# Rounding in a quantised FFN: from the int16 conversion to a chain of compares

**Profiler page.** The page is one execution under the profiler, slowest core; times in us unless marked ns, Lnnn a source line. Parts: engine busy times, 40 slices in busy tenths (PEclk is TensorE's granted clock), DMA queues, the critical chain, the costliest instruction groups (busy, mean ns, idle before and its releaser), DMA issues.

```text
span 12282.6 us, 66833 instructions; the slowest of 8 cores (12251.7 to 12282.6 us)
## 1 busy us (share of the span) xinstructions
PE 6304.0 (51%) x13061; PEld 1328.2 (11%) x13162; DVE 4575.4 (37%) x6067; ACT 2048.1 (17%) x3048; POOL 249.2 (2%) x456
## 2 busy tenths in 40 slices
PE   4445446778668576775522222322300266665656
PEld 0111111111111111111100000000000011111111
DVE  0221221211212332322279369369469423232323
ACT  1221221001001011010133033033133110101010
POOL 0000000000000000000000000000000000000000
PEclk9999999999999655656555555555555556565656
DMA  2101104555411222213200110100100112121212
GB/s 53 23 18 37 24 17 119 148 129 147 111 40 48 83 60 71 80 50 92 56 17 17 33 28 17 35 26 17 28 16 0 25 45 85 45 84 46 84 47 83
DMA packets 322410, 671.05 MB, mean 55 GB/s; under 512 B 40988, under 2 KB 68284, under 8 KB 316924
## 3 DMA queue, kind: packets, MB, share of 16 engines
q1 hardware_dynamic: 245648, 478.80, 12.7%
q0 software_dynamic: 68352, 156.23, 7.9%
q10 hardware_dynamic: 8044, 31.74, 0.8%
HBM read 759.65 MB, written 63.19 MB: 67 GB/s over the span
## 4 chain that ended last, share of the span: by engine, by line
PE 43%; DVE 26%; DMA 12%; issue 10%; DVEq 5%; ACT 4%; ACTq 0%; SPq 0%; POOLq 0%
PE pb L151 34%; DVE mbhsl L151 10%; PE pb L153 8%; DVEq L149 5%; DVE mbzsl L153 2%; DVE mbdA L151 2%; DMA mbwops<-Wout_t 1%; DVE mbsptmp L151 1%; DMA mbzsl<-z_hbm 1%; DMA qw<-fd_t 1%; DMA ml_x2s<-x_hbm 1%; DVE mbdtf L153 1%; DVE f1macc L151 1%; DVE f2macc L151 1%; DMA f2xs<-x_hbm 1%
## 5 line engine op out<-in xcount | busy, mean ns | idle before, releaser
L151 DVE TENSOR_TENSOR_SCAN mbhsl<-mbdA,mbhlast,mbzsl 128x512 bf16<-128x512 bf16 x960 | 1232.0, 1283 | 83.9 <-ACT mbdA L153 7.8
L151 PE MATMUL pb<-mbxln,mbwpan 128*128 128x512 bf16 x872 | 527.5, 605 | 1384.6 <-ACT mbxcr L153 1015.8
L151 PE MATMUL pb<-mbdtf,mbwops 128*128 128x512 bf16 x471 | 285.6, 606 | 1072.0 <-DVE mbdtf L153 873.6
L151 ACT ACTIVATE mbdA<-mbdtf,A_sb 128x512 bf16<-128x512 bf16 x960 | 692.6, 722 | 409.7 <-DVE mbdtf L153 340.6
L151 PE MATMUL pb<-f1xq,f1wq 128*128 128x512 f16 x896 | 546.7, 610 | 158.7 <-DVE f1xq L153 97.1
L151 PE MATMUL pb<-f2xq,f2wq 128*128 128x512 f16 x896 | 546.7, 610 | 157.6 <-DVE f2xq L153 96.0
L151 PE MATMUL pb<-f1xq,f1wu 128*128 128x512 f16 x896 | 546.9, 610 | 61.6
L151 PE MATMUL pb<-f2xq,f2wu 128*128 128x512 f16 x896 | 546.9, 610 | 61.6
L151 PE MATMUL pb<-ml_min,ml_dpan 128*128 128x512 bf16 x660 | 400.9, 607 | 65.3 <-issue 9.2
L151 PE MATMUL pb<-ml_nmb,ml_mpan 128*128 128x512 bf16 x602 | 367.3, 610 | 95.1 <-DVE ml_nmb L153 48.3
L153 PE MATMUL pb<-f2y,f2wd 128*128 128x512 f16 x1024 | 295.2, 415 | 216.8 <-DVE f2y L153 137.4
(11 more groups left out here) (327 smaller groups left out, 6904.7 us busy)
## 6 DMA issues: line engine op xcount, KB each, us to landing
f1wd<-wqd_hbm SPq DMA_DIRECT2D x256, 256.0 KB, 2.8
f2wd<-wqd_hbm SPq DMA_DIRECT2D x256, 256.0 KB, 2.9
qw<-fg_t SPq DMA_DIRECT2D x32, 1024.0 KB, 6.5
qw<-fu_t SPq DMA_DIRECT2D x32, 1024.0 KB, 5.9
qw<-fd_t SPq DMA_DIRECT2D x64, 512.0 KB, 4.7
f1wq<-wqg_hbm SPq DMA_DIRECT2D x128, 256.0 KB, 2.6
f1wu<-wqu_hbm SPq DMA_DIRECT2D x128, 256.0 KB, 2.6
mbwpan<-Win_t POOLq DMA_DIRECT2D x128, 256.0 KB, 4.0
```

The costliest lines, as they stand in the source:

```text
L151: getattr(eng, it[1])(*it[2], **it[3])
```

**Timings so far.**

- median of 3 runs: 12291.14 us (12283.28 to 12291.29)
- profiled execution: 12284.19 us; span of the slowest core 12282.6 us
- busy: TensorE, VectorE, ScalarE: 6304.0, 4575.4, 2048.1 us (51%, 37%, 17%)
- chain that ended last: TensorE, VectorE, DMA, issue: 43%, 26%, 12%, 10%
- a weight panel's three VectorE passes (128 x 2048, 48 panels): 1.283, 1.227 and 0.694 us
- granted TensorE clock of core 6, 10281 to 10350 us (first half of a down projection): 0.83

**Reference program.**

```python
def _weight_quant(w):
    scale = 1.0 / jnp.clip(jnp.mean(jnp.abs(w)), 1e-05)
    return jnp.clip(jnp.round(w * scale), -1.0, 1.0) / scale      # value
def _act_quant(x):
    scale = 127.0 / jnp.clip(jnp.max(jnp.abs(x), axis=-1, keepdims=True), 1e-05)
    return jnp.clip(jnp.round(x * scale), -128.0, 127.0) / scale  # value
def _bitlinear(x, w):
    return jnp.einsum('bsi,oi->bso', _act_quant(x), _weight_quant(w))
# HIDDEN = 1024, INNER = 4096
gate = jax.nn.silu(_bitlinear(x, w_gate)); up = _bitlinear(x, w_up)
return _bitlinear(gate * up, w_down)

x = x + attn_and_mlp(layernorm(x))
x = x + ffn(layernorm(x))
x = x + mamba(layernorm(x))
x = x + ffn(layernorm(x))
```

**Modification.** The rounding by a large constant and an int16 tile is replaced. For the weights the product is kept in float32, and the ternary value is the difference of two comparisons, with 0.5 and with -0.5. For the activations a new function, emit_round, still rounds to the nearest integer with the constant, takes the difference to the unrounded value, and then strips binary digits, one per level, by a comparison and an addition, with 4 levels for the input and 5 for the hidden values. Every instruction of it signals a semaphore. The tiles gs, ysb and macc serve as scratch.

```diff
+def emit_round(P, y_ap, y_nm, ri_ap, ri_nm, t1, t1n, t2, t2n, out_ap, out_nm,
+               levels, extra_reads=()):
+    base = float(2 ** (levels - 1))
+    P.e("vector", "tensor_scalar", t1, y_ap, MAGIC, None, ALU.add,
+        reads=(y_nm,), writes=(t1n,), tok=True)
+    P.e("vector", "tensor_scalar", ri_ap, t1, MAGIC, None, ALU.subtract,
+        reads=(t1n,), writes=(ri_nm,), tok=True)
+    P.e("vector", "scalar_tensor_tensor", t2, ri_ap, -1.0, y_ap,
+        ALU.mult, ALU.add, reads=(ri_nm, y_nm), writes=(t2n,), tok=True)
+    P.e("vector", "tensor_scalar", t2, t2, base + 0.5, None, ALU.add,
+        reads=(t2n,), writes=(t2n,), tok=True)
+    k = base
+    for _ in range(levels):
+        P.e("vector", "tensor_scalar", t1, t2, k, -k, ALU.is_ge, ALU.mult,
+            reads=(t2n,), writes=(t1n,), tok=True)
+        P.e("vector", "tensor_tensor", t2, t2, t1, ALU.add,
+            reads=(t2n, t1n), writes=(t2n,), tok=True)
+        k /= 2
+    P.e("vector", "scalar_tensor_tensor", t1, t2, -1.0, y_ap,
+        ALU.mult, ALU.add, reads=(t2n, y_nm), writes=(t1n,), tok=True)
+    P.e("vector", "tensor_scalar", out_ap, t1, 0.5, None, ALU.add,
+        reads=(t1n,) + tuple(extra_reads), writes=(out_nm,), tok=True)
...
-        wqi16 = [sb(f"wqi16{i}", [128, 16, 128], I16) for i in range(2)]
-        qdmy = [sb(f"qdmy{i}", [128, 16, 128], F16) for i in range(2)]
+        qmod = [sb(f"qmod{i}", [128, 16, 128], F32) for i in range(2)]
+        qdmy = qmod
...
-                P.e("vector", "tensor_scalar", v, v, c.betaS[:, bcol:bcol + 1],
-                    MAGIC, ALU.mult, ALU.add,
-                    reads=(bn, "betaS"), writes=(bn,), tok=True)
-                P.e("vector", "tensor_scalar", qi, v, MAGIC, None, ALU.subtract,
-                    reads=(bn, "betaS"), writes=(qin,), tok=True)
-                P.e("vector", "tensor_scalar", q, qi, 1.0, -1.0, ALU.min,
-                    ALU.max, reads=(qin,), writes=(qn,), tok=True)
+                P.e("vector", "tensor_scalar", md, v, c.betaS[:, bcol:bcol + 1],
+                    None, ALU.mult,
+                    reads=(bn, "betaS"), writes=(mdn,), tok=True)
+                P.e("vector", "tensor_scalar", q, md, 0.5, None, ALU.is_gt,
+                    reads=(mdn,), writes=(qn,), tok=True)
+                P.e("vector", "tensor_scalar", v, md, -0.5, None, ALU.is_lt,
+                    reads=(mdn,), writes=(bn,), tok=True)
+                P.e("vector", "tensor_tensor", q, q, v, ALU.subtract,
+                    reads=(qn, bn), writes=(qn,), tok=True)
...
             for i in range(DT):
                 P.e("vector", "tensor_tensor", macc[:], xl16[:, i, :], rqb[:],
-                    ALU.mult, reads=(nb("xl16"), nb("rqb")), writes=(nb("macc"),))
-                P.e("vector", "tensor_scalar", macc[:], macc[:], MAGIC, None,
-                    ALU.add, reads=(nb("macc"),), writes=(nb("macc"),))
-                P.e("vector", "tensor_scalar", xqi[:], macc[:], MAGIC, None,
-                    ALU.subtract, reads=(nb("macc"),), writes=(nb("xqi"),))
-                P.e("vector", "tensor_copy", xq16[:, i, :], xqi[:],
-                    reads=(nb("xqi"), nb("rqb"), nb("macc")),
-                    writes=(nb("xq16"),), tok=(i == DT - 1))
+                    ALU.mult, reads=(nb("xl16"), nb("rqb")), writes=(nb("macc"),),
+                    tok=True)
+                emit_round(P, macc[:], nb("macc"), xqi[:], nb("xqi"),
+                           gs[:], nb("gs"), ysb[:], nb("ysb"),
+                           xq16[:, i, :], nb("xq16"), levels=4,
+                           extra_reads=(nb("rqb"),))
...
             def yquant(i):
                 P.e("vector", "tensor_tensor", ymacc[:], y16[:, i, :], yrb[:],
                     ALU.mult, reads=(nb("y16"), nb("yrb")),
-                    writes=(nb("ymacc"),))
-                P.e("vector", "tensor_scalar", macc[:], ymacc[:], MAGIC, None,
-                    ALU.add, reads=(nb("ymacc"),), writes=(nb("macc"),))
-                P.e("vector", "tensor_scalar", yqi[:], macc[:], MAGIC, None,
-                    ALU.subtract, reads=(nb("macc"),), writes=(nb("yqi"),))
-                P.e("vector", "tensor_copy", yq16[:, i, :], yqi[:],
-                    reads=(nb("yqi"), nb("yrb"), nb("ymacc"), nb("macc")),
-                    writes=(nb("y16"),), tok=True)
+                    writes=(nb("ymacc"),), tok=True)
+                emit_round(P, ymacc[:], nb("ymacc"), yqi[:], nb("yqi"),
+                           gs[:], nb("gs"), macc[:], nb("macc"),
+                           yq16[:, i, :], nb("y16"), levels=5,
+                           extra_reads=(nb("yrb"),))
```

More of the change, by code:

```diff
@@ L853, in emit @@
                     accum_out=acc[jp][:, j:j + 1],
-                    reads=(bn,), writes=(an, f"qdmy{j % 2}"), tok=True)
+                    reads=(bn,), writes=(an, f"qmod{j % 2}"), tok=True)
             return emit
@@ L885, in emit @@
                 v = buf[:].rearrange("p k m -> p (k m)")
-                qi = wqi16[j % 2][:].rearrange("p k m -> p (k m)")
-                qin = f"wqi16{j % 2}"
+                md = qmod[j % 2][:].rearrange("p k m -> p (k m)")
+                mdn = f"qmod{j % 2}"
                 q = wq16[j % 2][:].rearrange("p k m -> p (k m)")
                 qn = f"wq16{j % 2}"
-                P.e("vector", "tensor_scalar", v, v, c.betaS[:, bcol:bcol + 1],
-                    MAGIC, ALU.mult, ALU.add,
-                    reads=(bn, "betaS"), writes=(bn,), tok=True)
-                P.e("vector", "tensor_scalar", qi, v, MAGIC, None, ALU.subtract,
-                    reads=(bn, "betaS"), writes=(qin,), tok=True)
-                P.e("vector", "tensor_scalar", q, qi, 1.0, -1.0, ALU.min,
-                    ALU.max, reads=(qin,), writes=(qn,), tok=True)
+                P.e("vector", "tensor_scalar", md, v, c.betaS[:, bcol:bcol + 1],
[7 more added lines that the diff above has]
+                    reads=(qn, bn), writes=(qn,), tok=True)
                 if ispan:
@@ L940, in phase_ffn @@
         xqi = sb("xqi", [128, TS], I16)
+        yqi = sb("yqi", [128, TS], I16)
         xq16 = sb("xq16", [128, DT, TS], F16)
@@ L954, in phase_ffn @@
         ysb = sb("ysb", [128, TS], F32)
-        yqi = sb("yqi", [128, TS], I16)
         yq16 = y16
```

**Outcome.** Run time went up by 22.6%.

The changed kernel takes 15068.29 us (median of 8 runs, 15060.21 to 15078.57) against 12284.87 us (8 runs): 1.2265 times as long, 95% interval 1.2251 to 1.2278, or 2783 us more. It was predicted at 14,990 us.

A forecast was written before the change was run, and what follows sets the result against it. The prediction took VectorE's serial rounding of hidden and input blocks, on the path ahead of TensorE's matmuls, as the bound. 12291 + 2208 (hidden) + 478 (input) + 20 (weight panels) gave about 14,997 us; it predicted 14,990, between 14,850 and 15,200.

The forecast's parts named there:

- VectorE sets the pace of the half: First half of the down projection: rounding takes 10.7 us per hidden block, adding 276 us per slice, 2208 us in all.
- The two microseconds that the forecast took as TensorE's need: Down projection: TensorE needs two microseconds per hidden block, far below VectorE's 10.7 us.
- The price of an instruction goes by its form: Rounding chains: width and operand kind set each instruction's time, 0.425 to 0.692 us, plus a 0.09 us gap.
- The feared case: Digit loop: comparisons run at 0.692 us, 0.265 us more in each of 1536, adding some 400 us.
- The input blocks are ahead of the first gate matmul and hide nothing: Before the gate matmuls: eight input blocks take 77 us against 17.4, 60 us more per slice, 478 us in all.
- The weight panels cost little: Weight rounding: a fourth pass adds 140 us of VectorE work over 48 panels beside matmuls, 20 us on the path.
- The work does not hide in VectorE's idle time: Both FFN stages: hiding in VectorE's idle 63% would leave about 12,300 us; given almost nothing, 0.005 faster, 0.005 the same.
- The sum: Whole kernel: 12291 + 2208 + 478 + 20, about 14,997 us; 14,990 us predicted, 0.99 slower.

**Why the prediction was right.**

The main cause of the 2783 us is the length of the dependent VectorE chain by which a hidden block is rounded, in the half of the down projection where TensorE takes the blocks one by one. It went from 4 to 17 instructions, a block from about 2 to 10.69 us, and the half from 64 to 68 us to 347 us in each of eight slices: 2245 us in the trace, and 2238 us when this part was changed alone. With the ten instructions of the digit loop taken out again, a block took 4.19 us and 1679 of the 2238 us came back.

- **VectorE sets the pace of the half.** Right. TensorE's four matmuls took 1.9 us of each 10.7. VectorE had set the pace before the change too: there the four took 1.03 us of every 1.89 and TensorE then waited 0.86 us for the next block. The two microseconds that the forecast took as TensorE's need were thus VectorE's own pace; nothing hung on it, since 10.7 is far above either. The forecast was 276 us more per slice; it was 281 on average, because about 5 us follow the last block where 2 were allowed, and because the slice from which the time before was read was among the slowest of the eight (67.9 us, their mean is 66.4).
- **The price of an instruction goes by its form, taken from rows of the kernel before.** Right. The comparisons ran at 0.427 us, the float32 additions at 0.692, both scalar_tensor_tensors at 0.692 and 0.693, and the gap was 0.094 us where 0.09 was taken. The feared case, comparisons at 0.692, did not occur.
- **The input blocks are ahead of the first gate matmul and hide nothing.** Right: 478 us were forecast, the trace shows 474, and with the input blocks changed alone the kernel took 485 us more.
- **The weight panels cost little.** Right in kind, too small in size: 20 us were counted on the path, without a working, and 55 (37 to 79) were measured with the weights changed alone. The 2.8 us more per panel were rightly judged to lie beside matmuls. What was missed is the order of two queues. On VectorE's queue the MLP's products stand behind a panel's passes and behind its wait for a load: TensorE waited 47 us for these products where it had waited 14. On SyncE's queue the load of the next panel, and at a slice's end the load of the next slice's input, stand behind the store of the panel before, which waits for the panel's last pass, now 2.7 us later: TensorE waited 138 us for the next slices' statistics where it had waited 115. This is read from the traces; no run changed the order of a queue.
- **The work does not hide in VectorE's idle time.** Right: VectorE was busy only 47% of the changed kernel's span, and yet the loss is whole, since TensorE has nothing else ready in these stretches.
- **The sum.** 14,990 us were forecast and 15068.29 measured, 78 us more. About 37 of them are the hidden halves and 35 the panels, both forecast too small; no large error was balanced by another.

Two other explanations were tried. The first is a slower TensorE: a hidden block's four matmuls took 1.88 us where they had taken 1.03. But without the digit loop they took 1.89 us too, and the half still fell from 347 to 137 us. Only behind the last block of a half is there no rounding left to cover them, which is 0.85 us per half as an estimate from the two times. The second is the semaphore signal on every instruction: with 14 of the 17 signals of a hidden block and 12 of the 15 of an input block taken away, the kernel took 14998.82 us, 1.2188 times its kernel before instead of 1.2265. That is 95 us, uncertain by about 30, and 78 us by the traces. The Trainium skill (VectorE: DVE Perf Modes, Rules for kernel authors) advises to save operations rather than semaphores; 1679 us for ten instructions a block against 78 to 95 us for up to fourteen signals agrees with it.

**What to carry to other kernels.**

Before putting a longer elementwise formula into a loop, look whether the next engine takes its blocks one by one: if it does, count the dependent instructions, price each by a row of the same form and width, add the gap, and compare with the time that the consumer needs per block. An engine's idle share of the whole span, 63% for VectorE here, says nothing on that. For work interleaved with another stage, the busy time added is not the cost, but it is not free either: look at what stands behind it in the same queue, and at what stands behind its store in the queue that issues the transfers.

**What the runs showed of the hardware that was not expected.**

A signal on a VectorE instruction cost 0.016 us in the gap behind it (0.094 against 0.078 us), although the next instruction had to wait for a drain in either case. The Trainium skill (VectorE: DVE Perf Modes, The DRAIN you can't avoid) reports from a run of eight copies that a semaphore per operation costs nothing extra there. In this chain of dependent instructions with explicit drains it does, by this measurement.

The same four matmuls of the down projection took 1.03 us when the groups came every 1.9 us, and 1.88 us when they came every 10.7 us. The timeline of TensorE, in the first slice of the first FFN before, then in the same slice and in the last one after:

```profile
3984.74 1.57 PE L153 MATMUL pb<-f1y,f1wd 128*128 128x512 f16 x4 [0.66 <-DVE f1y L153]
3986.97 1.03 PE L153 MATMUL pb<-f1y,f1wd 128*128 128x512 f16 x4 [0.66 <-DVE f1y L153]
3988.86 1.03 PE L153 MATMUL pb<-f1y,f1wd 128*128 128x512 f16 x4 [0.86 <-DVE f1y L153]
```

```profile
4163.70 1.88 PE L153 MATMUL pb<-f1y,f1wd 128*128 128x512 f16 x4 [8.82 <-DVE f1y L153]
4174.40 1.88 PE L153 MATMUL pb<-f1y,f1wd 128*128 128x512 f16 x4 [8.82 <-DVE f1y L153]
...
14682.92 1.88 PE L153 MATMUL pb<-f2y,f2wd 128*128 128x512 f16 x4 [8.90 <-DVE f2y L153]
```

The table of stretches gives 0.50 (1.2 GHz) for the last of these and 1.00 for the two before it, at the same 1.88 us. The 1.00 there is not a granted clock. The first clock record of this core's trace is at 4479.2 us, a rise to full, and the table shows 1.00 wherever no record lies. Three stretches of the changed kernel: the half ahead of that record, the time behind the rise, and the last half (us, TensorE busy and matmuls, then the other engines; the clock is the third number from the end).

```profile
4109.70:4456.40 346.70, 59.17 (x126) 13.74 (x127) 291.72 (x544) 0.62 (x1) 0.00 (x0) 1.00 0.08 23
4479.20:4516.70 37.50, 32.73 (x133) 10.31 (x131) 2.08 (x3) 0.00 (x0) 0.00 (x0) 1.00 0.66 196
14650.70:14997.80 347.10, 59.26 (x126) 13.81 (x127) 291.76 (x545) 0.00 (x0) 0.00 (x0) 0.50 0.08 23
```

TensorE was busy for 0.47 us per matmul in the first and the last, and for 0.25 us in the second. In the kernel before, the first record is a rise at 3985.9 us, and the groups fall from 1.57 to 1.03 us there. So the clock of a stretch ahead of the first record is read from the durations of its matmuls, and the mean clock of a whole core, which counts that time as full, comes out too high. The lower rate cost next to nothing here, since TensorE waited for VectorE.
